# An MLP phase with a top-k search on VectorE: order of SyncE's work in a slot, and the search's due time

## The chip, the cores and the metric

The kernel runs on one core of one Trainium2 chip. Its time is the device time of one execution in microseconds (us); of three runs the median is 1968.33 us (1966.95 to 1973.69). The core's engines work on their own instruction streams and wait for one another through semaphores: TensorE (PE) multiplies matrices, VectorE (DVE), ScalarE (ACT) and GpSimd (POOL) do elementwise work, SyncE (SP) only issues transfers.

## The reference, cut to what matters

2 x 1024 tokens of width 512 go through causal attention, a gated FFN with dequantised weights (1792 inner columns), an MLP that keeps of each row the half of 1376 gate values that is largest in magnitude, and the same FFN again, each with a layer norm before and a residual behind:

```python
x = x + attn(_layernorm(x), ...)
x = x + ffn(_layernorm(x), ...)            # silu(x @ gate) * (x @ up) @ down
s = silu(_layernorm(x) @ w_gate.T)         # I = 1376
_, idx = top_k(-abs(s), 688)               # the 688 smallest of each row
s = s.at[rows, idx].set(0.0)
x = x + (s * (_layernorm(x) @ w_up.T)) @ w_down.T
x = x + ffn(_layernorm(x), ...)
```

## The kernel before, in words

Three phases follow one another: projections, attention, and from about 675 us on the MLP phase (`phase_mlp`), the only one that the change touches. It works on 8 chunks of 256 tokens (two tiles of 128). Every product is made of three fp16 products, of high and low parts.

`mlp_order` lists the stages: for each chunk `f1` (first FFN, 14 slots), `gates` (8 units: gate and up columns for one tile each), `down` (8 units) and `f2` (second FFN, 14 slots), interleaved so that an FFN of another chunk mostly stands between a chunk's gates and its down. Between `gates` of chunks 1, 4 and 7 and the down stage behind them (of chunks 0, 3 and 6) stands none. A slot is one FFN block or one unit on TensorE, and what the other engines do beside it. Each engine has its own stream in the same order of slots, and inside a slot a fixed order; nothing is reordered at run time.

The top-k of chunk k is a search on VectorE for a threshold: 31 trials (items 0 to 30; L1651 counts tile 0 on VectorE, L1587 tile 1 on ScalarE) and 18 finishing items (31 to 48) that make a 0/1 mask `kept` for each tile: counts (L1686), ties (L1692), a running sum (scan, L1696), and two combinations (L1698, L1701). `mlp_stages` spreads the items over the slots between `gates` k and `down` k. Each slot earns a budget, the largest rate that any chunk still open needs to be done in time; an item goes into the slot when at least half its cost is there. The due time of chunk k is in this line: the slots left before `down` k, without the last two.

```python
ahead = [(l, d) for q, _slot, l, d in own[n:] if q < at["down", k]][:-2]
```

From the slot n in which a tile's last item falls, the rest of its way is fixed: GpSimd multiplies the products `pp` by the mask in halves (L1463) in slots n and n+1, ScalarE copies the high part (L1615) in n+1, GpSimd makes the low part in halves (L1469) in n+2 and n+3, and SyncE transposes the result (L1416, `turn_masked`) in n+3. `product_tk` of `down` k waits for that transpose.

Beside this runs the row path of the next stage: statistics on VectorE (L1279 to L1285), `rstd` on GpSimd (L1271), `d_xn` on VectorE (L1292), a high half on ScalarE (L1304) and low halves on GpSimd (L1308), and two row transposes on SyncE (L1317, `shift`). In a gates stage statistics stand in unit 2, `d_xn` in 3, L1304 in 4, the rest in 5.

SyncE also loads weights into a ring of four buffers: gate weights (L1398, `load_g`; those of units 6 and 7 in unit 3, once unit 3 is done) and down weights (L1407, `load_d`; for these three down stages the first two in unit 5 and the others in unit 7, once units 5 and 7 are done). SyncE's stream waits in order, so what stands behind a wait goes out later.

Inside a slot GpSimd does: low part of `h` (L1453), `rstd`, row halves, masks, masked low parts. ScalarE, in an FFN slot: SiLU (L1593), a trial, high part of `h` (L1598), more trials, L1304, L1615. VectorE: `h` (L1708) or the gate product (L1716), residual adds (L1726), statistics, `d_xn`, search items.

Of the kernel before, what the change touches and what calls it, by code (L numbers as in the profile page):

```python
# [54 lines left out]
def wait(eng, sem, value):  # L55

    if isinstance(value, int) and value <= 0:
        return
    eng.wait_ge(sem, value)
# [1130 lines left out]
def phase_mlp(nc, ident, w_gate, w_up, w_down, wgu_scr, wd_scr, x1_scr, out):  # L1190
# [18 lines left out]
    with ExitStack() as ctx:  # L1209
# [161 lines left out]
        o_st = sem("o_st")  # L1371

        stages = mlp_stages(NC, GU, DU, TPC, RING, DG, XR)
        first = stages[0].use

# [6 lines left out]
        @block.sync  # L1382
        def _(sp):
            def load_x(c):
                if c >= XR:
                    sp.wait_ge(o_st, 16 * (c - XR + 1))
                sp.dma_start(X[:, c % XR, :, :], x1_scr[c * CW:(c + 1) * CW, :].rearrange("(t p) d -> p t d", p=P)
                             ).then_inc(x_in[c % XR], 16)

            def load_g(k, f):  # L1390
                c, m, r = f // 2, f % 2, f % RING
                if f >= RING:
                    wait(sp, gm_ok, GU * k + TPC * (c - 1))
                elif k == 1:
                    wait(sp, gm_ok, TPC * ((f + RING) // 2 + 1))
                elif k > 1:
                    wait(sp, dm_ok, DU * (k - 2) + DG + f + 1)
                sp.dma_start(ring[r][:, 0:2 * KB * TKW], wgu_scr[m, c].rearrange("p a k w -> p (a k w)")  # L1398
                             ).then_inc(ring_in[r], 16)

            def load_d(k, d):
                if k + 1 < NC:
                    wait(sp, gm_ok, GU * (k + 1) + TPC * (3 + d // 2))
                else:
                    wait(sp, dm_ok, DU * (k - 1) + DG + d + 1)
                full = min(DB, TKB - 1 - DB * d)
                sp.dma_start(ring[d][:, 0:full * 2 * D].rearrange("p (j w) -> p j w", j=full),  # L1407
                             wd_scr[DB * d:DB * d + full].rearrange("j p a d -> p j (a d)")).then_inc(ring_in[d], 16)
                if full < DB:
                    sp.dma_start(ring[d][0:ROWS_LAST, full * 2 * D:(full + 1) * 2 * D],  # L1410
                                 wd_scr[TKB - 1, 0:ROWS_LAST].rearrange("p a d -> p (a d)")).then_inc(ring_in[d], 16)

            def turn_masked(k, t):
                sp.wait_ge(pad_ok, 4 + TPC * k + t + 1)
                sp.wait_ge(ml_ok, 2 * (TPC * k + t + 1))
                sp.dma_start_transpose(turned[k % 2][:, t, :, :], halves[k % 2][:, t, :, :].rearrange("p a n -> p (a n)")  # L1416
                                       ).then_inc(mt_in[t], 16)

            def store(s):

                sp.wait_ge(xa_ok, TPC * (s.user + 1))
                sp.dma_start(out[s.c * CW:(s.c + 1) * CW, :].rearrange("(t p) d -> p t d", p=P),
                             X[:, s.c % XR, :, :]).then_inc(o_st, 16)

            for c in range(XR):
                load_x(c)
            for f in range(RING):
                load_g(0, f)
            for s in stages:
                for slot in s.slots:  # L1430
                    for u, t in slot.shifts:
                        norms[u.name].shift(sp, u, t)
                    for k, t in slot.masked_turns:
                        turn_masked(k, t)
                    for k, f in slot.gate_loads:
                        load_g(k, f)
                    for k, d in slot.down_loads:
                        load_d(k, d)
                    for done in slot.stores:
                        store(done)  # L1440
                    for c in slot.refills:
                        load_x(c)
            store(stages[-1])
            sp.wait_ge(o_st, 16 * NC)
# [392 lines left out]
def mlp_stages(NC, GU, DU, TPC, RING, DG, XR):  # L1837
# [8 lines left out]
    at = {(s.kind, s.c): n for n, s in enumerate(stages)}  # L1846
# [37 lines left out]
    for s, after in zip(stages, stages[1:] + [None]):  # L1884
# [6 lines left out]
        elif s.kind != "gates":  # L1891
# [11 lines left out]
    own = [(p, slot, spans[s.kind], evictions[s.kind] + 700 * len(slot.taken) + 1800 * len(slot.stats)  # L1903
            + 1100 * len(slot.scaled))
           for p, s in enumerate(stages[first:last], first) for slot in s.slots]
    items = [(k, n) for k in range(NC) for n in range(len(costs))]
    budget = 0
    for n, (p, slot, span, duty) in enumerate(own):
        rate = 0
        for k in range(NC):  # L1910
            ahead = [(l, d) for q, _slot, l, d in own[n:] if q < at["down", k]][:-2]
            left = sum(costs[item] for c, item in items if c <= k)
            if left and ahead:
                rate = max(rate, (left + sum(d for _l, d in ahead)) / sum(l for l, _d in ahead))
        budget = min(budget + span * rate - duty, 6000)
        while items and p > at["gates", items[0][0]]:
            k, item = items[0]
            left = sum(q < at["down", k] for q, _slot, _l, _d in own[n:])
            if budget < costs[item] // 2 and left > 3:
                break  # L1920
            slot.items.append(items.pop(0))
            budget -= costs[item]
# [62 lines left out]
```

## Time and profile before

| what | value |
|---|---|
| median of 3 runs | 1968.33 us |
| profiled execution, its own time | 1973.73 us |
| its span | 1971.9 us |
| busy: TensorE, VectorE, ScalarE, GpSimd | 93%, 73%, 52%, 39% of the span |
| mean granted TensorE clock | 0.977 of full speed |

A row of the timeline gives start, duration, engine, line, operation and tiles; in brackets stands how long the engine was idle before it, and what released it. A row that merges several instructions says so (x12). The MLP phase takes the span from about 675 us to the end.

### The profile page before, as it was taken

Reading aid. Unit: us, or ns where it says so; the run is one execution under the profiler, and the core shown is the slowest. Engines: PE = TensorE matmul, PEld = TensorE weight load, DVE = VectorE, ACT = ScalarE, POOL = GpSimd, SP = SyncE. Lnnn points to the kernel's source line nnn. Section 1 sums busy time; section 2 is a strip of 40 time slices with the busy share of each in tenths; the row PEclk is TensorE's granted clock in tenths of the full one; section 3 lists DMA queues with packets and bytes.
Section 4 is the critical chain, followed back from the end, with each engine's and each line's share of the span. In section 5 each row is a group of like instructions: output and inputs, shape, how many; then the busy total and the mean of one; then the engine's idle time right before and its main releaser. Section 6 shows DMA issues by size and latency. Waiting matters only on the chain.

```text
span 1971.9 us, 39587 instructions
## 1 busy us (share of the span) xinstructions
PE 1837.5 (93%) x14968; PEld 1123.6 (57%) x14968; DVE 1430.5 (73%) x2798; ACT 1031.7 (52%) x1888; POOL 762.1 (39%) x922
## 2 busy tenths in 40 slices
PE   7998888898899798999999999999999999989979
PEld 3443333333333475775776776666776766747746
DVE  6567778788882313987888988887888789869821
ACT  4234677777785122654654645535546546536411
POOL 4685756566762111223215124132151151322331
PEclk9998899999999898999999999999999999999989
DMA  7864544555434604106131331225142142071010
GB/s 236 236 198 141 151 118 122 139 149 159 147 112 125 218 1 126 12 12 176 49 126 42 90 125 42 90 75 144 57 122 73 40 133 73 12 201 34 12 40 12
DMA packets 217133, 205.70 MB, mean 104 GB/s; under 512 B 136400, under 2 KB 173264, under 8 KB 216992
## 3 DMA queue, kind: packets, MB, share of 16 engines
q1 hardware_dynamic: 210992, 187.77, 33.5%
q0 software_dynamic: 4272, 12.91, 2.0%
q10 hardware_dynamic: 1728, 3.15, 0.4%
q8 instruction: 87, 1.43, 0.3%
q14 instruction: 54, 0.44, 0.1%
HBM read 147.39 MB, written 33.62 MB: 92 GB/s over the span
## 4 chain that ended last, share of the span: by engine, by line
PE 53%; DVE 5%; POOL 3%; issue 2%; DMA 2%; ACT 1%; SPq 0%; DVEq 0%; ACTq 0%
PE acc L1517 13%; PE ga L1507 13%; PE ub L1507 13%; PE acc L1550 5%; PE ga L1535 5%; PE ub L1535 5%; POOL pp L1463 1%; DVE kept L1701 1%; DMA ring<-wd_scr 1%; DMA ring<-wgu_scr 1%; POOL ax L1469 1%; DVE kept L1698 1%; DVE kept L1696 0%; POOL lohi L1453 0%; POOL rstd_f L1271 0%
## 5 line engine op out<-in xcount | busy, mean ns | idle before, releaser
L1453 POOL TENSOR_TENSOR lohi<-h,lohi 128x256 f16<-128x256 f32 x224 | 177.0, 790 | 732.5 <-ACT lohi L1598 732.3
L1587 ACT ACTIVATE kept<-ax,T 128x1376 f16<-128x1376 f32 x248 | 357.3, 1441 | 138.8 <-DVE T L1659 134.8
L1651 DVE TENSOR_SCALAR_CACHE_REDUCE junk<-ax,T 128x1376 f16<-128x1376 f32 x248 | 406.1, 1638 | 0.9
L1067 ACT ACTIVATE pr<-s 128x512 f32<-128x512 f32 (+2 forms) x640 | 320.6, 554 | 97.7 <-PE s L956 77.2
L649 DVE TENSOR_REDUCE mx<-s 128x2 f32<-128x1024 f32 (+2 forms) x300 | 320.0, 1114 | 67.2 <-PE s L628 35.2
L1507 PE MATMUL ga<-xT_f,w_gate 128*128 128x256 f16 x2688 | 333.4, 274 | 11.8 <-DVE h L1708 7.6
L1507 PE MATMUL ub<-xT_f,w_up 128*128 128x256 f16 x2688 | 333.9, 275 | 0.0
L1517 PE MATMUL acc<-w_down,lohi 128*128 128x512 f16 x1344 | 326.4, 379 | 2.1 <-POOL lohi L1453 2.0
L1507 PEld LDWEIGHTS ga<-xT_f,w_gate 128*128 128x128 f16 x2688 | 263.2, 98 | 88.1 <-DVE h L1708 13.3
L1507 PEld LDWEIGHTS ub<-xT_f,w_up 128*128 128x128 f16 x2688 | 264.9, 99 | 32.3
L1708 DVE SCALAR_TENSOR_TENSOR h<-ub,g 128x256 f32<-128x256 f32 x224 | 94.1, 420 | 183.7 <-ACT g L1593 183.6
L1517 PEld LDWEIGHTS acc<-w_down,lohi 128*128 128x128 f16 x1344 | 131.1, 98 | 118.5 <-POOL lohi L1453 4.1
L1593 ACT ACTIVATE g<-ga 128x256 f32<-128x256 f32 x224 | 84.4, 377 | 192.3 <-PE ub L1507 191.8
L968 PE MATMUL po<-pr,Va 128*32 128x512 f32 (+3 forms) x1536 | 164.1, 508 | 0.2 <-ACT pr L1067 0.2
L950 PE MATMUL s<-Q,K 49*128 49x512 f16 (+3 forms) x768 | 127.1, 340 | 31.8 <-ACT pr L1067 16.9
L1598 ACT ACTIVATE lohi<-h 128x256 f16<-128x256 f32 x224 | 91.5, 408 | 109.2 <-DVE h L1708 75.0
L1535 PE MATMUL ga<-ring,xT_g 128*128 128x344 f16 x768 | 125.5, 314 | 10.3 <-DMA ring<-wgu_scr 8.8
L1550 PE MATMUL acc<-ring,pp 128*128 128x512 f16 (+1 forms) x528 | 122.4, 390 | 13.0 <-DMA ring<-wd_scr 7.6
L950 PEld LDWEIGHTS s<-Q,K 49*128 49x128 f16 x768 | 37.4, 94 | 154.3 <-ACT pr L1067 135.8
L1535 PE MATMUL ub<-ring,xT_g 128*128 128x344 f16 x768 | 123.0, 310 | 0.6 <-DMA ring<-wgu_scr 0.6
L628 PE MATMUL s<-K,Q 48*128 48x512 f16 (+2 forms) x720 | 109.9, 336 | 8.4 <-DVE mx L649 4.4
L1659 DVE TENSOR_SCALAR T<-T,pat,nextb 128x1 int32<-128x1 int32 x496 | 112.7, 269 | 0.0
(179 smaller groups left out, 2659.5 us busy)
## 6 DMA issues: line engine op xcount, KB each, us to landing
ring<-wgu_scr SPq DMA_DIRECT2D x64, 688.0 KB, 5.4
ring<-wd_scr SPq DMA_DIRECT2D x24, 768.0 KB, 6.2
wgu_scr<-tk_h POOLq DMA_DIRECT2D x32, 172.0 KB, 2.7
q_scr<-qk_h SPq DMA_DIRECT2D x16, 256.0 KB, 2.6
k_scr<-qk_h SPq DMA_DIRECT2D x16, 256.0 KB, 4.5
v_scr<-v_f SPq DMA_DIRECT2D x16, 256.0 KB, 5.3
Q<-q_scr SPq DMA_DIRECT2D x64, 64.0 KB, 2.1
K<-k_scr SPq DMA_DIRECT2D x64, 64.0 KB, 2.1
```

Source lines behind the costliest of these rows:

```text
L649: self.nc.vector.tensor_reduce(dst.rearrange("p (t j) -> p t j", t=NT)[:, :, p0:p1], scores.rearrange("p t (j k) -> p t j k", k=w), AX.X, ...
L950: mm = nc.tensor.matmul(o[t], K[i][rows, p, kb * P:(kb + 1) * P], Q[i][rows, p, f * BANK + lo:(f + 1) * BANK], start=True, stop=not diag)
L968: mm = nc.tensor.matmul(po[32 * j:32 * j + 32, lo:BANK], Va[i][:, kb, j, :], pr[:, g % NPR, j, 0:BANK - lo], start=(kb == 0), stop=(g + 1 ...
L1067: nc.scalar.activation(pr[:, g % NPR, NP * t + p0:NP * t + p1, 0:w], scores, ACT.Exp, scale=SCALE).then_inc(e2_ok, 1)
L1453: nc.gpsimd.tensor_tensor(hT[j % 2][:, 1, :], h[j % 2][:, :], hT[j % 2][:, 0, :], ALU.subtract).then_inc(hl_ok, 1)
L1507: m = nc.tensor.matmul(bank[:, 0:CW], w[:, a, k, j * P:(j + 1) * P], norm.xT[:, b, k, :], start=(n == 0), stop=(n == len(ops) - 1))
L1517: m = nc.tensor.matmul(acc(s, t)[:, :], hT[j % 2][:, a, t * P:(t + 1) * P], w_down[:, b, j, :], start=(j == 0 and a == 0 and b == 0), stop ...
L1535: mm = nc.tensor.matmul((ga, ub)[m][v % 2][:, 0:TKW], norms["g"].xT[:, a, kb, t * P:(t + 1) * P], wr[:, b, kb, :], start=(n == 0), stop=(n ...
L1550: m = nc.tensor.matmul(acc(s, t)[:, :], turned[k % 2][0:w, t, a * TKB + j, :], wr[:, b, :], start=(j == 0 and a == 0 and b == 0), stop=(j ...
L1587: nc.scalar.activation(kept[0][:, :], ax[k % 2][:, 1, 0:I_TK], ACT.Sign, scale=-1.0, bias=TF[:, 1:2], accum_out=cnt[:, 1:2]).then_inc(c1_o ...
L1651: nc.vector.tensor_scalar(junk[:, :], ax[k % 2][:, 0, 0:I_TK], TF[:, 0:1], -float(KZERO), ALU.is_lt, ALU.add, accum_out=cnt[:, 0:1]).then_ ...
L1659: nc.vector.tensor_scalar(T[:, t:t + 1], T[:, t:t + 1], pat[:, t:t + 1], nextb[:, i:i + 1], ALU.bitwise_xor, ALU.bitwise_xor).then_inc(u_o ...
```

## The change

Two edits. On SyncE, in each slot, the transposes of masked products (`turn_masked`) move behind the loads of gate and down weights; row transposes stay first. In `mlp_stages` the due time of a search leaves out the last three slots before `down` k and not the last two.

```diff
--- before.py
+++ after.py
@@ -1430,12 +1430,12 @@
                 for slot in s.slots:
                     for u, t in slot.shifts:
                         norms[u.name].shift(sp, u, t)
-                    for k, t in slot.masked_turns:
-                        turn_masked(k, t)
                     for k, f in slot.gate_loads:
                         load_g(k, f)
                     for k, d in slot.down_loads:
                         load_d(k, d)
+                    for k, t in slot.masked_turns:
+                        turn_masked(k, t)
                     for done in slot.stores:
                         store(done)
                     for c in slot.refills:
@@ -1908,7 +1908,7 @@
     for n, (p, slot, span, duty) in enumerate(own):
         rate = 0
         for k in range(NC):
-            ahead = [(l, d) for q, _slot, l, d in own[n:] if q < at["down", k]][:-2]
+            ahead = [(l, d) for q, _slot, l, d in own[n:] if q < at["down", k]][:-3]
             left = sum(costs[item] for c, item in items if c <= k)
             if left and ahead:
                 rate = max(rate, (left + sum(d for _l, d in ahead)) / sum(l for l, _d in ahead))
```

SyncE's written-out stream is the same row for row in both kernels. The others differ; three places follow. On VectorE, `gates` of chunk 1, from the statistics in unit 2 on, first of the kernel before, then of the changed one (`kept1` is the mask of tile 1, `pp1` the gate products of chunk 1):

```order
L1277 MEMSET carrier_f1 128x1
L1279 BN_STATS stats_f1<-X 128x6 x2
L1281 MEMSET carrier_f1 128x1
L1283 BN_AGGR mv_f1<-stats_f1 128x2 x2
L1285 TENSOR_SCALAR rstd_f1<-mv_f1 128x2
L1689 TENSOR_SCALAR nties<-nlow 128x1
L1716 SCALAR_TENSOR_TENSOR pp1<-ub1,g1 128x344
L1292 TENSOR_SCALAR d_xn<-X,mv_f1,rstd_f1 128x512 x2
L1692 TENSOR_SCALAR junk<-ax0,thr 128x1376
L1716 SCALAR_TENSOR_TENSOR pp1<-ub0,g0 128x344
L1696 SCALAR_TENSOR_TENSOR kept1<-junk 128x1376
L1698 SCALAR_TENSOR_TENSOR kept1<-kept1,nties,junk 128x1376
```

Here the scan (L1696) is the eleventh row, behind `d_xn`. The same place of the changed kernel:

```order
L1277 MEMSET carrier_f1 128x1
L1279 BN_STATS stats_f1<-X 128x6 x2
L1281 MEMSET carrier_f1 128x1
L1283 BN_AGGR mv_f1<-stats_f1 128x2 x2
L1285 TENSOR_SCALAR rstd_f1<-mv_f1 128x2
L1696 SCALAR_TENSOR_TENSOR kept1<-junk 128x1376
L1716 SCALAR_TENSOR_TENSOR pp1<-ub1,g1 128x344
L1292 TENSOR_SCALAR d_xn<-X,mv_f1,rstd_f1 128x512 x2
L1716 SCALAR_TENSOR_TENSOR pp1<-ub0,g0 128x344
L1698 SCALAR_TENSOR_TENSOR kept1<-kept1,nties,junk 128x1376
```

The scan has moved ahead: it stands between the statistics and the gate product ahead of `d_xn`.

On GpSimd, `gates` of chunk 4, from the masks of tile 0 of chunk 3 to its tile 1 (`d_xs` are the row halves):

```order
L1463 TENSOR_TENSOR pp<-pp,kept 128x688 x2
L1468 MEMSET ax 128x32
L1469 TENSOR_TENSOR ax<-pp,ax 128x688
L1271 TENSOR_TENSOR rstd_f<-rstd_f,d_neghalf 128x2
L1469 TENSOR_TENSOR ax<-pp,ax 128x688
L1308 TENSOR_TENSOR d_xs<-d_xn,d_xs 128x512 x2
L1463 TENSOR_TENSOR pp<-pp,kept 128x688 x2
L1468 MEMSET ax 128x32
L1469 TENSOR_TENSOR ax<-pp,ax 128x688 x2
```

One low-part half stands ahead of `rstd` and one behind it. The same place of the changed kernel:

```order
L1463 TENSOR_TENSOR pp<-pp,kept 128x688
L1453 TENSOR_TENSOR lohi<-h,lohi 128x256
L1463 TENSOR_TENSOR pp<-pp,kept 128x688
L1468 MEMSET ax 128x32
L1469 TENSOR_TENSOR ax<-pp,ax 128x688 x2
L1271 TENSOR_TENSOR rstd_f<-rstd_f,d_neghalf 128x2
L1463 TENSOR_TENSOR pp<-pp,kept 128x688
L1308 TENSOR_TENSOR d_xs<-d_xn,d_xs 128x512 x2
L1463 TENSOR_TENSOR pp<-pp,kept 128x688
L1468 MEMSET ax 128x32
L1469 TENSOR_TENSOR ax<-pp,ax 128x688 x2
```

Both low-part halves of tile 0 (L1469) now stand ahead of `rstd` (L1271), and the first mask half of tile 1 (L1463) ahead of the row halves (L1308). `gates` of chunk 7 changes likewise; in that of chunk 1 only the latter moves.

On ScalarE, `f2` of chunk 1, slots 3 to 5, around the high part of tile 1's masked products (L1615):

```order
L1593 ACTIVATE g<-ga 128x256
L1598 ACTIVATE lohi<-h 128x256
L1587 ACTIVATE kept,cnt<-ax,T 128x1376
L1304 ACTIVATE d_xs<-d_xn 128x2x512
L1593 ACTIVATE g<-ga 128x256
L1587 ACTIVATE kept,cnt<-ax,T 128x1376
L1598 ACTIVATE lohi<-h 128x256
L1615 ACTIVATE ax<-pp 128x1376
L1593 ACTIVATE g<-ga 128x256
```

Between the row copy (L1304) and L1615 stands the next slot's SiLU, trial and high part. The same place of the changed kernel:

```order
L1593 ACTIVATE g<-ga 128x256
L1598 ACTIVATE lohi<-h 128x256
L1587 ACTIVATE kept,cnt<-ax,T 128x1376
L1304 ACTIVATE d_xs<-d_xn 128x2x512
L1615 ACTIVATE ax<-pp 128x1376
L1593 ACTIVATE g<-ga 128x256
L1587 ACTIVATE kept,cnt<-ax,T 128x1376
L1598 ACTIVATE lohi<-h 128x256
```

L1615 now stands right behind the row copy.

## Rows read from the trace of the kernel before

**Rows 1.** view of waits, TensorE: line, releaser: us in total, times, longest

```profile
PE ga L1535 <- DMA ring<-wgu_scr: 8.8, 3, 3.4
...
PE acc L1550 <- DMA ring<-wd_scr: 7.6, 4, 2.8
...
PE ub L1535 <- DMA ring<-wgu_scr: 0.6, 1, 0.6
```

**Rows 2.** busy times by stretch (us; instructions; PEclk is the granted clock)

```profile
780.00:900.00 120.00, 120.00 (x913) 89.16 (x912) 103.48 (x255) 71.01 (x127) 31.62 (x38) 1.00 0.15 41
...
1175.00:1215.00 40.00, 36.72 (x276) 27.25 (x275) 33.64 (x68) 20.29 (x35) 23.58 (x21) 0.96 0.41 120
...
1300.00:1356.00 56.00, 49.41 (x288) 28.15 (x286) 41.75 (x80) 22.70 (x35) 19.66 (x15) 0.97 0.59 159
...
1720.00:1776.00 56.00, 49.59 (x289) 28.62 (x287) 35.25 (x75) 22.51 (x35) 17.25 (x13) 0.94 0.70 183
...
1880.00:1912.00 32.00, 21.84 (x98) 10.36 (x99) 7.08 (x16) 3.12 (x5) 6.47 (x8) 0.88 0.25 62
```

**Rows 3.** timeline, gates stage of chunk 4: start us, us, engine, line [idle before]

```profile
1318.13 1.31 POOL L1271 TENSOR_TENSOR rstd_f<-rstd_f,d_neghalf 128x2 f32<-128x2 f32 x1 [7.06 <-DVE rstd_f L1285]
...
1319.41 1.49 POOL L1469 TENSOR_TENSOR ax<-pp,ax 128x688 f16<-128x688 f32 x1
...
1321.30 2.76 SPq L1416 DMA_TRANSPOSE pp<-ax  x1
...
1324.11 1.04 SPq L1398 DMA_DIRECT2D ring<-wgu_scr  x2
...
1327.32 2.11 DVE L1701 SCALAR_TENSOR_TENSOR kept<-ax,thr,kept 128x1376 f16<-128x1376 f32 x1
...
1329.26 1.91 PE L1535 MATMUL ga<-ring,xT_g 128*128 128x344 f16 x12 [3.44 <-DMA ring<-wgu_scr]
...
1331.63 6.44 SPq L1407 DMA_DIRECT2D ring<-wd_scr  x4
...
1336.98 4.05 PE L1550 MATMUL acc<-ring,pp 128*128 128x512 f16 x18
...
1343.62 6.61 PE L1550 MATMUL acc<-ring,pp 128*128 128x512 f16 x22 [2.59 <-DMA ring<-wd_scr]
```

**Rows 4.** timeline, gates stage of chunk 7 and the down stage behind it

```profile
1744.85 3.23 PE L1535 MATMUL ga<-ring,xT_g 128*128 128x344 f16 x12 [3.29 <-DMA ring<-wgu_scr]
...
1760.49 12.23 PE L1550 MATMUL acc<-ring,pp 128*128 128x512 f16 x48 [2.82 <-DMA ring<-wd_scr]
```

**Rows 5.** groups by line, the MLP phase: count, busy us, mean ns

```profile
L1308 POOL TENSOR_TENSOR d_xs<-d_xn,d_xs 128x512 f16<-128x512 f32 x42 | 61.7, 1477 | 42.1 <-ACT d_xs L1304 42.1
...
L1463 POOL TENSOR_TENSOR pp<-pp,kept 128x688 f32<-128x688 f32 x32 | 47.4, 1491 | 11.5 <-DVE kept L1701 11.5
```

**Rows 6.** timeline, `f2` of chunk 1 and `f1` of chunk 7

```profile
1201.78 1.35 ACT L1615 ACTIVATE ax<-pp 128x1376 f16<-128x1376 f32 x1 [3.34 <-POOL pp L1463]
...
1203.91 1.89 PE L1507 MATMUL ga<-xT_f,w_gate 128*128 128x256 f16 x12 [2.61 <-DVE h L1708]
...
1596.69 1.47 PE L1507 MATMUL ga<-xT_f,w_gate 128*128 128x256 f16 x12 [1.17 <-DVE pp L1716]
```

**Rows 7.** timeline, before the last down stage

```profile
1880.16 11.07 SPq L1416 DMA_TRANSPOSE pp<-ax  x2
...
1884.66 3.50 PE L1550 MATMUL acc<-ring,pp 128*128 128x512 f16 x9 [4.80 <-issue]
```

**Rows 8.** timeline, gates stage of chunk 1

```profile
905.27 2.80 SPq L1416 DMA_TRANSPOSE pp<-ax  x1
...
912.82 1.91 PE L1535 MATMUL ga<-ring,xT_g 128*128 128x344 f16 x12 [2.10 <-DMA ring<-wgu_scr]
```

**Rows 9.** timeline, `f1` of chunk 6: scan and `rstd`

```profile
1447.18 3.02 DVE L1696 TENSOR_TENSOR_SCAN kept<-junk 128x1376 f16<-128x1376 f16 x1
...
1447.35 3.34 POOL L1271 TENSOR_TENSOR rstd_f<-rstd_f,d_neghalf 128x2 f32<-128x2 f32 x1 [0.57 <-DVE rstd_f L1285]
```


## The prediction

> **What bounds the kernel now.** I read the list of what TensorE waited for, then busy times by stretch, then the timeline around each long wait. TensorE is busy through nearly the whole MLP phase: it never stops from 780 to 900 us, with VectorE at 103.48 of 120 us (86%) [rows 2]. So only TensorE's stops and the stretches in which its clock is down can be won. Its stops there are few: 8.8 and 0.6 us for gate weights into the ring and 7.6 for the down weights [rows 1], 4.80 before the last down stage [rows 7], and some for `h`, the longest 2.61 [rows 6]. They stand where a chunk's search ends. The clock falls from 2.4 to 1.2 GHz behind such stops: (1 - granted clock) x length gives 1.6 us in the stretch 1175 to 1215, 1.7 in 1300 to 1356, 3.4 in 1720 to 1776 and 3.8 in 1880 to 1912 [rows 2].
>
> The chain at the worst place, the gates stage of chunk 4, which ends at 1336.98 us [rows 3]: GpSimd's `rstd` (L1271) idles 7.06 us for VectorE's statistics. The second half of the masked low part (L1469) stands behind it on GpSimd and runs at 1319.41; SyncE's transpose (L1416) waits for that and holds SyncE from 1321.30 for 2.76 us; the gate weights behind it on SyncE go out at 1324.11, and TensorE, free at 1325.82, gets them at 1329.26.
>
> **The reordering on SyncE by itself.** Written out, SyncE's stream is the same in both kernels, instruction for instruction: under the new plan the masked transposes reach a slot that holds loads, and the new order inside a slot puts them where they stood. I cost it at nothing. What changes is VectorE, ScalarE and GpSimd: the search of five chunks (0, 2, 3, 6, 7) now takes one slot less, and masks and masked parts move one slot earlier there, and for tile 1 of chunk 5.
>
> **Gates stages of chunks 4 and 7, gate weights.** The masked low part moves from unit 2 to unit 1 and stands ahead of `rstd`, so SyncE's transpose no longer hangs on the statistics. The loads then wait only for unit 3. Units 4 and 5 are 48 matmuls of about 0.146 us, 7.0 us, so unit 3 ended at 1318.8; a load takes 5.15 us (1324.11 to 1329.26) and lands at 1324.0, before 1325.82. Chunk 4 gets 3.44 + 0.6 = 4.0 us back, chunk 7 gets 3.29 [rows 1, 3, 4]. Bounds: all of it, or half if the transpose, now issued while the first pair of loads is in flight, holds SyncE longer than 2.76 us.
>
> **The same stages, down weights.** Here something is late next. SyncE loads them behind two row transposes, which need GpSimd's row halves (L1308). GpSimd now runs the first mask half of tile 1 ahead of those, and the mask waits for the end of the search (L1701, which ended at 1329.43 [rows 3]). I put that end 4 us earlier, 1325.5. Then 1.5 for the mask, 3.0 for two row halves [rows 5] and 1.4 for the last transpose: the loads go out at 1331.4, as before (1331.63). But TensorE is now there 4.0 us sooner, 1333.0 instead of 1336.98. Landing took no more than 5.35 us [rows 3], so TensorE waits about 3.8 to 4.4, I take 4.1, instead of the 2.59 us (chunk 7: 2.82) that it waited for the third load after the first two [rows 3, 4]. That third load, released by unit 7, took 6.6 us (1336.98 to 1343.62); after unit 7 at 1333.0 it is there at 1339.6, before TensorE is through with the first two (1337.1 + 4.05), so the two waits don't add up. Cost +1.5 and +1.3; bounds -2.8 (this wait goes too) and +2.6 each.
>
> **FFN stages after a search.** In `f2` of chunk 1 ScalarE waited 3.34 us for a mask half (L1463) before it could do the next SiLU, and TensorE stood 2.61 us [rows 6]. The mask half moves to a slot without a row half, so at least 1.48 of the 3.34 go [rows 5], and in which ScalarE first copies the rows (L1304), so more of it is covered. I take 2.1 of the 2.61 back. In `f1` of chunk 7 the wait of 1.17 for a gate product held up in the same way goes [rows 6], as the first mask half is ready some 2 us sooner; the bound is 0 for both.
>
> **The last down stage.** TensorE finished its FFN at 1879.86 and waited 4.80 us for the transpose issued at 1880.16 [rows 7]. Mask and low part move one slot; a slot is 30 matmuls, 120.00 / 913 x 30 = 3.94 us [rows 2]. Issued at 1876.2 and landed 4.5 later, 1880.7, it leaves 0.9 to wait: -3.9. Bounds -4.8 and -2.
>
> **A loss: the gates stage of chunk 1.** The masks of tile 0 keep their slots, so the masked low part still stands behind `rstd`; and the scan (L1696) of tile 1 moves to right behind the statistics. In `f1` of chunk 6 that order is already there: the scan began at 1447.18, `rstd` at 1447.35, and `rstd` lasted 3.34 us, to 0.49 past the scan's end (1450.20) [rows 9]; without the scan it would need about those 0.5. So 2.8 us are added ahead of the transpose issued at 905.27, and the gate weights, 2.10 us late before [rows 8], come 4.9 late: +2.8 (bounds 0 and +4.5). The Trainium skill (SBUF — State Buffer, Who interferes with whom) says that a VectorE instruction with two SBUF inputs and a GpSimd instruction reading SBUF exclude each other for the whole instruction, whichever started first going on. The trace agrees (`rstd` ends right behind the scan); by that rule alone `rstd` could also come first, and the loss would be near 0.
>
> **Clock.** Where a stop goes, the fall behind it goes: 1.6 (1175 to 1215), 1.7 (half of 3.4, chunk 7) and 1.7 of the 3.8 around 1884; the rest belongs to stops that stay [rows 2]. The longer stop in chunk 1 may bring a fall, 1.7 at even odds, +0.9. Together -4.1 (bounds 0 and -8). Not each stop has a fall: 2.10 us at 912.82 had none in its block of 1.91 us, while 2.82 at 1760.49 had 48 matmuls in 12.23 us instead of some 10.8 at 4.05 / 18 [rows 3, 4, 8]. The Trainium skill (TensorE: Matmul & The Clock Gate, What's actually happening) calls the number of slow matmuls run-variable; by that the sum without any clock term is -8.9.
>
> **Sum.** -4.0 + 1.5 - 3.3 + 1.3 - 2.1 - 1.2 - 3.9 + 2.8 - 4.1 = -13.0 us against the profiled execution (1973.7 us, span 1971.9). That is 5.4 us above the median; I set the difference against the median: 1968.3 - 13.0 = 1955.3 us.
>
> **Rivals.** Differences within 0.3%, 5.9 us, are no change.
> - The gate-weight waits only become down-weight waits. For: the row transposes now hang on the end of the search. Against: the loads went out no later in my count. Chunks 4 and 7 then bring nothing (4.5 less) and their clock stays (1.7 less): -6.8, 1961.5 us.
> - The down-weight waits shrink as well, since all work on GpSimd comes sooner. Against: the mask ahead of the row halves. Two times 4.1 us and two clock falls of 1.7 more: -24.6, 1943.7 us.
> - VectorE becomes the bound: five searches squeezed by one slot each, on an engine at 86%, whose idle time is partly waiting inside a trial. If it has no room, TensorE waits a slot in each, 5 x 3.94 = 19.7: +6.7, 1975.0 us, slower. It decides once TensorE shows waits for `h` in stretches like 780 to 900, where it now has none [rows 2]. Against: the squeeze is one slot in 33 to 39, 3%, against 14% idle.
> - The plan's items move in the list but not in time, because VectorE waits for gate products anyway: no gain, 1968 us. Against: L1701 stands behind two waits at most.
>
> **How the numbers follow.** Chances: forecast 0.60 (1949 to 1962 by itself), waits moved to the down weights 0.17, more gained 0.10, VectorE the bound 0.07, nothing moved 0.06. The range 1944 to 1968 holds the first two and most of the third. Faster: most of 0.60, half of 0.17, and 0.10, some 0.75; same 0.17; slower 0.08.
>
> **What would show it.** Right: no wait for gate weights in the gates stages of chunks 4 and 7, one of 4 us for the down weights behind each, under 1 us before the last down stage, no 2.6 us stop in `f2` of chunk 1, and in chunk 1's gates stage an `rstd` of over 3 us with a wait near 5. Wrong: waits for `h` spread over the search stretches, or the gate weights still behind the transpose.

## The result, and the profile after

The changed kernel takes 1954.88 us (median of 6 runs, 1947.72 to 1961.3), the kernel before beside it 1968.26 (1966.95 to 1976.41): ratio 0.9924, 95% interval [0.9898, 0.995] (the quotient of the two medians is 0.9932). The forecast was 1955.3. The profiled execution of after took 1961.3 us, span 1959.5, which is 12.4 less than before's span.

That 12.4 is not all the change's. In before the MLP phase (the first `L1507` matmul of `f1` of chunk 0) starts at 683.87 us, in after at 681.43, and nothing ahead of it was touched. So 2.4 us lie outside, and the phase itself went from 1288.0 to 1278.1 us: 10.0 less. Below, the phase of single profiled executions is compared, since it leaves that scatter out; falls of the clock inside the phase, which differ from one execution to the next (last section), stay in it.

What TensorE waited for, after (line, releaser: us in total, times, longest):

```profile
PE acc L1517 <- POOL lohi L1453: 6.2, 4, 2.6
PE acc L1550 <- DMA ring<-wd_scr: 5.9, 3, 2.6
PE ga L1535 <- DMA ring<-wgu_scr: 5.1, 1, 5.1
...
PE acc L1550 <- issue: 1.2, 1, 1.2
```

Against [rows 1], three waits for gate weights of 8.8 us became one of 5.1, in the gates stage of chunk 1; chunks 4 and 7 have none. The down weights still cost 5.9, and the first row is new in size. In the same view of before it reads:

```profile
PE acc L1517 <- POOL lohi L1453: 2.0, 4, 0.9
```

Gates stage of chunk 4, after, and the down stage behind it, answering [rows 3] (timeline):

```profile
1306.63 2.94 POOL L1469 TENSOR_TENSOR ax<-pp,ax 128x688 f16<-128x688 f32 x2
...
1311.81 6.67 SPq L1416 DMA_TRANSPOSE pp<-ax  x1
1318.30 0.69 POOL L1271 TENSOR_TENSOR rstd_f<-rstd_f,d_neghalf 128x2 f32<-128x2 f32 x1 [8.72 <-DVE rstd_f L1285]
...
1318.89 1.38 SPq L1398 DMA_DIRECT2D ring<-wgu_scr  x2
...
1325.04 1.49 POOL L1463 TENSOR_TENSOR pp<-pp,kept 128x688 f32<-128x688 f32 x1 [6.05 <-DVE kept L1701]
1326.49 2.27 POOL L1308 TENSOR_TENSOR d_xs<-d_xn,d_xs 128x512 f16<-128x512 f32 x2
...
1327.67 2.60 SPq L1317 DMA_TRANSPOSE xT_f<-d_xs  x2
1330.32 3.46 SPq L1407 DMA_DIRECT2D ring<-wd_scr  x4
...
1335.29 8.97 PE L1550 MATMUL acc<-ring,pp 128*128 128x512 f16 x33 [2.44 <-DMA ring<-wd_scr]
```

The masked low parts (L1469) run 12 us ahead of `rstd` now, the transpose (L1416) is over at 1318.48, and the second gate loads go out at 1318.89 instead of 1324.11. What is late next is the down weights: the row halves (L1308) stand behind the mask of tile 1 (L1463), which waited for the search.

Gates stage of chunk 1, after, answering [rows 8]:

```profile
900.59 3.02 DVE L1696 TENSOR_TENSOR_SCAN kept<-junk 128x1376 f16<-128x1376 f16 x1
...
900.75 3.33 POOL L1271 TENSOR_TENSOR rstd_f<-rstd_f,d_neghalf 128x2 f32<-128x2 f32 x1 [8.31 <-DVE rstd_f L1285]
904.06 1.49 POOL L1469 TENSOR_TENSOR ax<-pp,ax 128x688 f16<-128x688 f32 x1
...
905.62 2.72 SPq L1416 DMA_TRANSPOSE pp<-ax  x1
...
913.50 3.60 PE L1535 MATMUL ga<-ring,xT_g 128*128 128x344 f16 x12 [5.06 <-DMA ring<-wgu_scr]
```

`rstd` takes 3.33 us beside the scan, where it takes 0.69 with no scan beside it (gates stage of chunk 4 above, 1318.30 us; in before also here, at 903.04). Everything behind it is late, and TensorE's first 12 matmuls after the stop take 3.60 us instead of 1.91.

`f2` of chunk 0, after: a stop that the forecast did not have.

```profile
1047.90 3.37 DVE L1696 TENSOR_TENSOR_SCAN kept<-junk 128x1376 f16<-128x1376 f16 x1
...
1048.36 3.87 POOL L1308 TENSOR_TENSOR d_xs<-d_xn,d_xs 128x512 f16<-128x512 f32 x1
...
1052.24 2.78 POOL L1469 TENSOR_TENSOR ax<-pp,ax 128x688 f16<-128x688 f32 x1
1054.98 2.01 POOL L1453 TENSOR_TENSOR lohi<-h,lohi 128x256 f16<-128x256 f32 x1
...
1057.05 1.47 PE L1517 MATMUL acc<-w_down,lohi 128*128 128x512 f16 x6 [2.61 <-POOL lohi L1453]
```

The scan moved one slot forward, into the slot of the second row half. The row half (3.87 us here, 1.15 in the slot before) and the masked low part are drawn out beside VectorE, and the low part of `h` (L1453), which TensorE needs, queues behind both. `f1` of chunk 6 shows the same stop, 2.61.

The last down stage, after, answering [rows 7]:

```profile
1872.86 2.10 PE L1550 MATMUL acc<-ring,pp 128*128 128x512 f16 x9 [1.15 <-issue]
```

Busy times by stage, after, whole stages this time (length, PE, PEld, DVE, ACT, POOL busy with counts, granted clock, DMA share, GB/s): chunk 1 gates and down 0; `f2` 0; `f2` 1; chunk 4 gates and down 3; `f1` 6; chunk 7 gates and down 6.

```profile
884.68:939.58 54.90, 48.18 (x271) 27.30 (x270) 36.08 (x72) 21.85 (x33) 18.52 (x14) 0.94 0.57 160
1022.39:1077.93 55.54, 52.57 (x410) 39.77 (x408) 48.94 (x96) 26.68 (x49) 32.53 (x26) 1.00 0.30 81
1177.61:1233.04 55.43, 52.90 (x410) 39.60 (x408) 48.73 (x115) 33.47 (x59) 25.55 (x26) 1.00 0.30 87
1302.11:1351.97 49.86, 46.84 (x271) 26.67 (x270) 35.46 (x75) 22.16 (x34) 14.90 (x14) 0.97 0.67 177
1434.78:1491.70 56.92, 53.95 (x411) 40.15 (x408) 48.82 (x96) 26.48 (x49) 32.58 (x26) 0.97 0.33 91
...
1715.21:1764.51 49.30, 46.68 (x271) 26.78 (x270) 35.74 (x75) 22.62 (x35) 15.28 (x14) 0.97 0.68 185
```

The same stages of before had 50.12, 55.65, 57.80, 53.62, 54.60 and 54.75 us; that of chunk 4 in full:

```profile
1302.06:1355.68 53.62, 47.03 (x271) 26.59 (x270) 39.73 (x79) 22.32 (x34) 18.38 (x14) 0.97 0.61 165
```

The length less PE's busy time is idle time; a higher busy time for the same matmuls is the lower clock. In after the idle time of chunk 4's stages is 3.0 us (before: 53.62 - 47.03 = 6.6).

### The profile page after: what moved, and what is told of

It is laid out like the page before. It is cut to its first block, busy times and chain, and to the rows that moved or that the text cites. A ratio compares the mean times of both kernels' runs of the same rounds, so it can differ in the third digit from the quotient of the medians.

```text
span 1959.5 us, 39587 instructions
## 1 busy us (share of the span) xinstructions
PE 1834.5 (94%) x14968; PEld 1124.2 (57%) x14968; DVE 1426.4 (73%) x2798; ACT 1030.8 (53%) x1888; POOL 754.4 (39%) x922
## 3 DMA queue, kind: packets, MB, share of 16 engines
q10 hardware_dynamic: 1728, 3.15, 0.4%
q8 instruction: 87, 1.43, 0.3%
## 4 chain that ended last, share of the span: by engine, by line
PE 55%; DVE 4%; POOL 3%; DMA 1%; issue 1%; ACT 1%; SPq 0%; DVEq 0%; ACTq 0%
PE acc L1517 14%; PE ga L1507 13%; PE ub L1507 13%; PE ga L1535 5%; PE ub L1535 5%; PE acc L1550 5%; DVE junk L1651 1%; DMA pp<-ax 1%; POOL lohi L1453 1%; POOL pp L1463 1%; POOL d_xs L1308 1%; POOL rstd_f L1271 1%; POOL ax L1469 1%; DVE kept L1701 0%; DVE junk L1686 0%
## 5 line engine op out<-in xcount | busy, mean ns | idle before, releaser
L1453 POOL TENSOR_TENSOR lohi<-h,lohi 128x256 f16<-128x256 f32 x224 | 171.8, 767 | 729.8 <-ACT lohi L1598 729.5
L1507 PE MATMUL ga<-xT_f,w_gate 128*128 128x256 f16 x2688 | 333.1, 274 | 7.2 <-DVE h L1708 3.2
L1507 PE MATMUL ub<-xT_f,w_up 128*128 128x256 f16 x2688 | 332.6, 274 | 0.0
L1507 PEld LDWEIGHTS ga<-xT_f,w_gate 128*128 128x128 f16 x2688 | 263.8, 98 | 82.6 <-DVE h L1708 5.7
L1507 PEld LDWEIGHTS ub<-xT_f,w_up 128*128 128x128 f16 x2688 | 264.3, 98 | 31.6
```

Of the source, the lines that this page charges most:

```text
L1453: nc.gpsimd.tensor_tensor(hT[j % 2][:, 1, :], h[j % 2][:, :], hT[j % 2][:, 0, :], ALU.subtract).then_inc(hl_ok, 1)
L1507: m = nc.tensor.matmul(bank[:, 0:CW], w[:, a, k, j * P:(j + 1) * P], norm.xT[:, b, k, :], start=(n == 0), stop=(n == len(ops) - 1))
```

## The experiments

The "lead" of a search is the number of last slots before `down` k that its due time leaves out: two is the old pace, three the new one. All are timed beside the kernel before on the same chip, in 5 rounds. That kernel's own median was 1967.17 us beside runs 1, 2, 4 and 5, 1965.7 beside 3, 6, 7 and 8, and 1967.28 beside 9 and 10, so runs are compared by their ratios. "Phase" is the MLP phase of one profiled execution (span less the start of the first `L1507` matmul); the columns behind it are lengths of stages in us: "g1 d0" is the gates stage of chunk 1 with the down stage of chunk 0, and so on; "end" runs from the end of down 6 to the start of the last `f2`.

| kernel | median us | ratio to before [95%] | phase | g1 d0 | f2 0 | f2 1 | g4 d3 | f1 6 | g7 d6 | end |
|---|---|---|---|---|---|---|---|---|---|---|
| before | 1968.26 | 1 | 1288.0 | 50.1 | 55.7 | 57.8 | 53.6 | 54.6 | 54.8 | 137.1 |
| after | 1954.88 | 0.9924 [0.9898, 0.995] | 1278.1 | 54.9 | 55.5 | 55.4 | 49.9 | 56.9 | 49.3 | 132.7 |
| 1 pace, old SyncE order | 1968.33 | 1.0005 [0.9986, 1.0025] | 1287.4 | 53.9 | 57.0 | 55.4 | 54.9 | 57.2 | 53.3 | 132.7 |
| 2 chunk 0 at two | 1952.11 | 0.9922 [0.9896, 0.9947] | 1272.2 | 50.4 | 57.1 | 55.4 | 49.6 | 55.5 | 49.3 | 132.7 |
| 3 low parts first | 1952.99 | 0.9928 [0.9912, 0.9944] | 1271.2 | 50.8 | 57.0 | 55.4 | 49.7 | 55.5 | 49.3 | 131.9 |
| 4 lead of four | 1969.04 | 1.0007 [0.999, 1.0023] | 1287.4 | 53.2 | 58.0 | 53.9 | 53.6 | 59.1 | 51.2 | 133.0 |
| 5 before, low parts first | 1954.81 | 0.9938 [0.9918, 0.9958] | 1273.4 | 50.1 | 55.6 | 57.8 | 48.4 | 54.6 | 47.9 | 135.6 |
| 6 row halves first | 1952.08 | 0.9927 [0.9899, 0.9954] | 1274.4 | 55.3 | 55.5 | 55.4 | 47.7 | 57.2 | 47.9 | 131.9 |
| 7 both | 1942.41 | 0.9873 [0.9859, 0.9888] | 1266.8 | 48.3 | 55.5 | 55.4 | 48.0 | 57.2 | 48.4 | 131.9 |
| 8 both, mixed leads | 1949.42 | 0.9924 [0.9905, 0.9944] | 1272.2 | 50.0 | 57.2 | 55.3 | 48.4 | 57.2 | 49.5 | 132.0 |
| 9 both, FFN lows later | 1946.0 | 0.989 [0.9871, 0.9908] | 1264.3 | 48.5 | 54.2 | 56.0 | 47.9 | 54.1 | 47.8 | 133.0 |
| 10 lead of four, turns later | 1957.25 | 0.9952 [0.9933, 0.997] | 1274.0 | 48.0 | 58.1 | 53.9 | 48.9 | 59.2 | 47.6 | 132.3 |

**1. The new pace with SyncE's old order.**

```diff
+                    for k, t in slot.masked_turns:
+                        turn_masked(k, t)
                     for k, f in slot.gate_loads:
...
                     for k, d in slot.down_loads:
                         load_d(k, d)
-                    for k, t in slot.masked_turns:
-                        turn_masked(k, t)
```

> The new pace with SyncE's old order inside a slot (masked transposes ahead of the ring loads). My theory: the reorder costs and brings nothing against the kernel before, but the new pace needs it. Without it the transpose of tile 1 stands ahead of the second pair of down weights in chunks 0, 3 and 6 and holds SyncE 3 to 8 us (7.98 us in the changed kernel, where it stands behind them), so that pair goes out 3 to 8 us late, of which TensorE has some 2 to 4 to spare: 1 to 4 us lost in each of three down stages, 1958 to 1967 us, 1961 likeliest. The transpose of tile 0 ahead of the first pair of gate weights costs them some 1.8 us, with 3 us to spare: nothing. Rival: the order inside a slot does nothing here either, 1955 us, and the waits for down weights stay as in the changed kernel (2.4 and 2.6 us, 0.8 in chunk 0).

All of the gain goes, more than I had put on it, though only two of the three down stages lose. SyncE and TensorE in the down stage of chunk 3, this kernel:

```profile
1326.85 1.12 SPq L1407 DMA_DIRECT2D ring<-wd_scr  x2
1331.27 4.74 SPq L1416 DMA_TRANSPOSE pp<-ax  x1
1336.06 1.10 SPq L1407 DMA_DIRECT2D ring<-wd_scr  x2
```

```profile
1341.41 4.02 PE L1550 MATMUL acc<-ring,pp 128*128 128x512 f16 x10 [4.04 <-DMA ring<-wd_scr]
```

The transpose goes between the two pairs of down weights, and the second pair makes TensorE stop 4.04 us (2.28 in chunk 6, none in chunk 0, none in after). The two stages are 5.0 and 4.0 us longer than in after: the stops and, for the rest, the clock (0.94 there instead of 0.97). So the new pace needs the new order. The new order alone does nothing: in the plan of the kernel before no slot holds both a masked transpose and a load, and SyncE's stream written out with the new order and the old pace is that of before, row for row.

**2. Chunk 0 at the old pace.**

```diff
-... < at["down", k]][:-3]
+... < at["down", k]][:-3 if k else -2]
```

> The changed kernel, but chunk 0's search keeps the old pace (two slots' lead); the plan of all other chunks is the same. My theory: the scan behind the statistics in the gates stage of chunk 1 costs the changed kernel 3.0 us of waiting for gate weights and some 1.8 more in clock; both go, the wait there is 2.1 again, and the time is 4.8 us under the changed kernel, 1950 us. Rival: the longer wait there only took the place of another one behind it (a down-weight wait), and the time stays at 1955.

```profile
911.61 1.91 PE L1535 MATMUL ga<-ring,xT_g 128*128 128x344 f16 x12 [2.33 <-DMA ring<-wgu_scr]
...
920.21 4.04 PE L1550 MATMUL acc<-ring,pp 128*128 128x512 f16 x18 [1.43 <-DMA ring<-wd_scr]
```

The wait there is 2.33 us instead of 5.06 and the two stages are 4.5 us shorter, 54.9 to 50.4, near the 4.8 expected. But only 1.8 us of that is idle time, because the waits for down weights grew from 0.81 to 2.03 us (1.43 and 0.60), as the rival has it in part; the other 2.7 us are the clock. The times cannot show it: 0.9922 and 0.9924 with intervals of 0.0025 to either side. That the loss in chunk 1 comes from chunk 0's pace is shown by the profile alone. The plan of every other chunk is the same in both.

**3. Masked low parts ahead of `rstd` on GpSimd, in the changed kernel.**

```diff
+                    for k, t, half in slot.masked_lows:
+                        masked_low(k, t, half)
                     for u in slot.stats:
                         norms[u.name].on_pool(pool, u)
...
-                    for k, t, half in slot.masked_lows:
-                        masked_low(k, t, half)
```

> The changed kernel, but GpSimd does the masked low parts of a slot ahead of the slot's rstd; in the new plan only the gates stage of chunk 1 has both in one slot. Theory: the transpose no longer hangs on the scan and the statistics, and the wait of 5.1 us for gate weights there goes; but the down weights stay behind the row halves, which stand behind the mask of tile 1 (search end 909.95), go out at 916.3 as now and land at 921.2, while TensorE would be there at 915.4. So 5 to 6 us of waiting for gate weights become 5 to 6 of waiting for down weights, and the time stays near the changed kernel's, 1951 to 1955 us. Rival: the whole stop goes with its clock, 8 us less, 1947.

The time fits. The edit also puts masked low parts ahead of a slot's row halves and masks, in all stages; the wait before the last down stage, 1.15 us in after, is gone. In the gates stage of chunk 1 there is no wait for gate weights left, and the stop has moved:

```profile
924.50 5.80 PE L1550 MATMUL acc<-ring,pp 128*128 128x512 f16 x19 [4.28 <-DMA ring<-wd_scr]
```

4.28 for down weights stand in place of 5.06 and two of 0.8. The stages are 4.1 us shorter all the same: 2.4 us less idle, the rest clock. One late load gave way to the next, only in part.

**4. A lead of four.**

```diff
-... < at["down", k]][:-3]
+... < at["down", k]][:-4]
```

> The changed kernel with a lead of four slots for all searches. My theory (TensorE's stops hang on where the masked parts stand against the statistics and the row halves, VectorE has room): in the gates stages of chunks 1, 4 and 7 the masked low part of tile 0 stands ahead of the statistics and the masks of tile 1 ahead of the row halves, the wait of 5.1 for gate weights and those of 2.4 and 2.6 for down weights shrink under 1 us each, with their clock 8 to 14 us less: 1941 to 1947 us. Rival: VectorE is the bound once five searches are squeezed by one more slot; TensorE then waits for h in the search stretches, and the time is 1955 to 1965.

Neither had it: no gain over the kernel before, and not for want of VectorE in the first place (run 10). No wait for gate weights over 0.3 us is left, and the first down weights are under 2.1 us late, but with four slots the transpose of tile 1 falls into unit 6, ahead of the loads of unit 7, and stops TensorE 3.28, 4.11 and 3.40 us for the second pair:

```profile
1320.38 1.12 SPq L1407 DMA_DIRECT2D ring<-wd_scr  x2
1321.85 7.26 SPq L1416 DMA_TRANSPOSE pp<-ax  x1
1329.15 1.10 SPq L1407 DMA_DIRECT2D ring<-wd_scr  x2
```

```profile
1334.79 5.53 PE L1550 MATMUL acc<-ring,pp 128*128 128x512 f16 x17 [4.11 <-DMA ring<-wd_scr]
```

**5. The kernel before, with the edit of 3.**

> The kernel before, but GpSimd does the masked low parts of a slot ahead of the slot's rstd (L1271). Old pace, old order on SyncE. My theory (the gate weights hung on GpSimd's order, not on the pace of the search): the waits for gate weights in the gates stages of chunks 1, 4 and 7 (2.10, 3.44 and 3.29 us) go, the row transposes no longer run beside those loads and hold SyncE some 3 us less, so that the down weights come no later against TensorE: 8.8 us less, 1 to 5 more with the clock; last down stage unchanged at 4.8. 1954 to 1958 us, as much as the whole change. Rival: the pace itself is what helps; the waits move to the down weights and the time is within 3 us of before, 1965 to 1968.

As expected: 0.9938, no wait for gate weights at all, and a phase 14.6 us shorter than before's, where the change won 10.0. Of those 4.6 us more, idle time is 1.2 and the clock 3.4, in one execution of each; by their ratios the two kernels are equal. In the gates stage of chunk 4 GpSimd, SyncE and TensorE show:

```profile
1297.51 2.94 POOL L1469 TENSOR_TENSOR ax<-pp,ax 128x688 f16<-128x688 f32 x2
```

```profile
1306.93 1.04 SPq L1398 DMA_DIRECT2D ring<-wgu_scr  x2
```

```profile
1322.22 4.00 PE L1550 MATMUL acc<-ring,pp 128*128 128x512 f16 x17 [1.47 <-DMA ring<-wd_scr]
```

So in the gates stages the pace was not needed: the masked low part had only to stand ahead of `rstd`. The pace is worth something outside them: `f2` 1 stays as long as before here, and the wait before the last down stage shrinks only from 4.80 to 3.30 us, against 1.15 with the pace. Those 1.5 us were not expected: the edit also lets the low part of tile 0 go ahead of a mask half (1.49 us) there.

**6. Row halves ahead of the mask of tile 1, in gates stages.**

```diff
+                    early = s.slots[n + 1].shifts if s.kind == "gates" and n + 1 < len(s.slots) else []
-                    for u, t in slot.shifts:
+                    for u, t in early if s.kind == "gates" else slot.shifts:
                         norms[u.name].low_half(pool, u, t)
```

> The changed kernel, but in gates stages GpSimd does the row halves (L1308) ahead of the first mask half of tile 1, which waits for the end of the search. Theory (the waits for down weights in chunks 4 and 7 hang on that mask standing ahead of the row halves): the rows are there at 1324.3 instead of 1326.5, the loads go out 2.2 us earlier, and the waits of 2.44 and 2.62 us shrink to 0.2 to 0.6 each; nothing in chunk 1, whose gate weights are late as before. 4 us less, and up to 3 more with the clock: 1948 to 1951. Rival: the loads are held by the ring (units still using the buffers) or by landing time, the waits stay over 2 us, 1955.

The waits for down weights in chunks 4 and 7 fall from 2.44 and 2.62 to 0.80 and 0.82:

```profile
1331.48 4.06 PE L1551 MATMUL acc<-ring,pp 128*128 128x512 f16 x18 [0.80 <-DMA ring<-wd_scr]
...
1340.51 4.69 PE L1551 MATMUL acc<-ring,pp 128*128 128x512 f16 x21 [1.12 <-DMA pp<-ax]
```

A wait of 1.1 for the masked product of tile 1 comes behind each (in after 0.58 in chunk 3, none in chunk 6). The stages get 2.2 and 1.4 us shorter, of which idle time is only 0.85 and 0.35; the rest is the clock (1.00 instead of 0.97). The place of the wait is shown; the time, 1952.1, is 1 us outside the theory's range, and its interval holds the rival's 1955 too.

**7. Both, 3 and 6.**

> The changed kernel with both of the other edits: masked low parts ahead of rstd, and row halves ahead of the mask of tile 1. Theory: in chunk 1 the wait for gate weights goes (5.1) and the down weights go out some 4 us earlier than now, so that at most 1 to 3.4 us of it comes back as a wait for them; chunks 4 and 7 as with the row halves alone. Together 9 to 14 us under the changed kernel: 1941 to 1946. Rival: each late load only gives way to the next one, and the time is over 1950.

1942.41 us, ratio 0.9873 [0.9859, 0.9888]: faster than both kernels, its interval clear of after's. Chunk 1's stages fall from 54.9 to 48.3, with a wait of 2.17 for down weights left there, and the granted clock is 1.00 in all three gates and down stages. Chunk 7 is not as with the row halves alone: its down weights come 1.66 and 0.91 late, as much as in after (2.62), and what its stages gain on after (49.3 to 48.4) is the clock.

```profile
913.26 4.04 PE L1551 MATMUL acc<-ring,pp 128*128 128x512 f16 x18 [2.17 <-DMA ring<-wd_scr]
```

**8. Both, with a lead of three only for chunks 2, 5 and 7.**

```diff
-... < at["down", k]][:-3]
+... < at["down", k]][:-(3 if k in (2, 5, 7) else 2)]
```

> As the kernel with both edits, but a lead of three slots only for chunks 2, 5 and 7 (whose ends lie in f2 of chunk 1, f1 of chunk 7 and ahead of the last down stage), two for the others. Theory: it keeps what the new pace won in FFN stages and at the end (waits of some 1 us where the kernel before had 2.6, 1.7 and 4.8), and in the gates stages what GpSimd's order wins by itself (down-weight waits of 3.4, 1.5 and 1.6): some 17 us under the kernel before, 1948 to 1953. Rival: chunk 6 and chunk 1 shift with the rates of the chunks behind them and bring stops of their own; then no better than either edit alone, 1955.

The time is in the range, but the kernel is slower than 7. `f2` of chunk 0 stops 3.15 us for the low part of `h`, and the second down weights of chunk 6 come 2.41 late. In the plan the rate is the largest that any chunk still to come asks for, so a lead set for one chunk moves the searches ahead of it as well: the masks of chunk 6 come one slot earlier than with the old pace, though its own lead is two. That is the rival's mechanism; its time did not come.

**9. Both, and in FFN stages a slot's masked low parts behind the next slot's low part of `h`.**

```diff
+                    held, lows = lows, slot.masked_lows
+                    if s.kind not in ("f1", "f2") or n == len(s.slots) - 1:
+                        held, lows = held + lows, []
+                    for k, t, half in held:
```

> The kernel with both edits on GpSimd, and in FFN stages a slot's masked low parts one slot later, behind the next slot's low part of h (L1453). Theory (the waits of 2.61 us in f2 of chunk 0 and f1 of chunk 6, which the new pace brought, come from that low part queuing behind a row half and a masked low part that run beside the scan): the low part starts 2.7 us sooner, both waits shrink under 0.7 us, and the time is 4 us under the kernel with both edits (0.9873 of before), 1938 us or 0.985 to 0.986. Rival: h itself is late because VectorE does the scan first; then the waits stay at 2.6 and the time at 0.987.

Half right. Both stops of 2.61 are gone, but a few blocks later one of 1.2 for `h` comes in each:

```profile
1057.45 1.48 PE L1512 MATMUL ga<-xT_f,w_gate 128*128 128x256 f16 x12 [1.22 <-DVE h L1713]
```

`f2` 0 and `f1` 6 are 1.4 and 3.1 us shorter than in 7 (1.4 each in idle time, the rest the clock), `f2` 1 and the end 0.6 and 1.1 longer. By time it can't be told from 7 (0.989 and 0.9873, the intervals overlap), and the gain forecast is not there.

**10. A lead of four, masked transposes behind the next slot's loads in gates stages.**

```diff
+                    held, turns = turns, slot.masked_turns
+                    if s.kind != "gates" or n == len(s.slots) - 1:
+                        held, turns = held + turns, []
+                    for k, t in held:
+                        turn_masked(k, t)
```

> The lead of four slots, but in gates stages SyncE does a slot's masked transposes behind the next slot's ring loads. Theory (a lead of four lost its gain because the transpose of tile 1 came to stand ahead of the second pair of down weights): the waits of 3.3, 4.1 and 3.4 us for them go to under 1 us each, with some clock; 8 to 14 us under the lead of four, 1955 to 1960. Rival (VectorE has no room for four): the waits for h and gate products in FFN stages cost what was lost, and the time stays over 1964.

```profile
1328.97 4.05 PE L1554 MATMUL acc<-ring,pp 128*128 128x512 f16 x18 [1.31 <-DMA ring<-wd_scr]
1334.11 3.45 PE L1554 MATMUL acc<-ring,pp 128*128 128x512 f16 x15 [1.09 <-DMA ring<-wd_scr]
```

The theory holds: 1957.25 us, the phase 13.4 us shorter than in 4, and the waits for the second pair are 1.09 in chunk 3 and none in the others. So it was the transpose's place, in the main, that took the gain of a lead of four. A price of the faster pace in FFN stages shows beside it: `f2` 0 and `f1` 6 take 2.6 and 2.2 us longer than with three (by idle time alone 0.6 and 2.9 longer; the clock makes up the difference either way).

## Why the prediction was right, and where not

The number was right, and the mechanism in the gates stages; but the profile's 12.4 us are 10.0 in the phase and 2.4 ahead of it, and the 10.0 are not made of the terms that I summed. Split by TensorE's own busy and idle time (the length of a stage less PE's busy time), idle fell from 49.3 to 40.0 us in the phase, busy time from 1238.8 to 1238.1.

- **The sum without the clock, -8.9 forecast, -9.25 measured as idle time.** Right as a sum, by errors that cancel.
- **Gate weights of chunks 4 and 7, -4.0 and -3.3.** Right; the waits are 0. The transpose held SyncE 6.67 us instead of 2.76 with loads in flight ahead of it, the case that I had as a bound, but it ended at 1318.48, just ahead of unit 3's end.
- **Down weights there, 4.1 each forecast.** The right place and the right cause (the mask ahead of the row halves, shown by run 6), but 2.44 and 2.62 measured. Mis-sized were the row halves, 2.27 us for two where I had 3.0, and the search's end, 1324.96 for 1325.5; so the loads went out at 1330.32 and not 1331.4, and they landed 5.0 us after that. The waits that stood there before were 2.59 and 2.82, so the terms +1.5 and +1.3 came out at -0.2 each. The idle time of the stages fell 3.6 and 3.8 us where the two terms gave 2.5 and 2.0.
- **`f2` of chunk 1, -2.1; `f1` of chunk 7, -1.2.** Measured in idle time: -0.8 and -1.7, so the first was put too high and the second too low. The two waits of [rows 6] are gone, but waits of 1.14, 0.60 and 0.61 stand in `f2` of chunk 1 instead.
- **The last down stage, -3.9.** 4.80 became 1.15, -3.65: right.
- **Chunk 1, +2.8.** The wait grew by 2.96, for the reason given: the scan ran first and `rstd` took 3.33. The case that `rstd` goes first did not come. Run 2 shows the cause, and run 3 that another stop lay behind it.
- **Left out: `f2` of chunk 0 and `f1` of chunk 6.** I had no term for them. They are the same event as in chunk 1, a scan moved beside work of GpSimd, and cost 0.4 and 1.3 us more idle time. [Rows 9] had shown what a scan does to GpSimd, and the plan where it would stand.
- **The clock, -4.1.** This step failed. Busy time in the phase fell by 0.7 us. The three falls that I counted out did go: in `f2` 1 (1.6 us less busy), one of two in chunk 7 (1.7 less), and the one at the last down stage (its first nine matmuls took 2.10 us instead of 3.50). What I put at +0.9 on the other side was far more: 2.7 for the fall in chunk 1, 1.0 for a new one in `f1` 6, and a longer fall ahead of the last `f2`, behind a stop of 3.95 us that both kernels have (granted clock 0.66 from 1892 to 1907 in after, 0.77 from 1907 to 1922 in before). The Trainium skill (TensorE: Matmul & The Clock Gate, What's actually happening) calls the number of slow matmuls at a kernel's start run-variable. These traces agree for stops inside a kernel: the stop of 2.61 us in `f2` of chunk 0 left the granted clock of that stage at 1.00 in after and at 0.97 in run 2, which has the same plan there. The sum without a clock term, -8.9, was nearer to the phase's -10.0 than the -13.0 on record.
- **SyncE's order at nothing.** True: with the old pace the new order leaves the stream as it was. But run 1 shows that the whole gain of the new pace hangs on it.

Of the rivals, the waits for down weights neither took over those for gate weights nor shrank by much (2.44 and 2.62 us, 2.59 and 2.82 before), and the plan's items did move in time (the search of chunk 3 ends at 1324.96, 1329.43 before). The rival of a bound VectorE had nothing for it: from 780 to 900 us TensorE has no stop in after either, with VectorE at 105.79 us (103.48 before, [rows 2]).

Why the median came out at the forecast is partly luck. The phase gives 10.0 us, the medians 13.4, and the interval of the ratio is some 5 us to either side. The -13.0 on record lies near the medians only with its clock term of -4.1, of which the profiled pair shows 0.7.

## What to carry to other kernels

Where an in-order queue (SyncE, GpSimd) carries work for several consumers, ask for each instruction what it waits for, and put those that wait long behind those that are due soon: one reorder on GpSimd (run 5) was worth as much as a new pace and a new SyncE order together. A stop removed is worth only its distance to the next late transfer, so list the next two before you sum, and look where else the same move of the plan lands. Forecast idle time and clock apart, and compare a phase, not the whole span, when the effect is under 1%.

## What the hardware did unexpectedly

The part ahead of the MLP phase is the same program in all twelve kernels, and took 672.2 to 687.2 us. The two ends, run 3 and run 4:

```profile
0.00:687.20 687.20, 601.34 (x6168) 259.51 (x6169) 480.53 (x587) 402.18 (x775) 400.24 (x553) 0.96 0.55 160
```

```profile
0.00:672.20 672.20, 589.35 (x6168) 255.39 (x6168) 480.78 (x587) 402.23 (x775) 400.26 (x553) 0.98 0.57 163
```

The busy time of VectorE, ScalarE and GpSimd is the same within 0.3 us; PE's is 12 us more (its weight loads 4 more), at a lower granted clock. 0.04 of 687 less 0.02 of 672 is 14 us, about the 15 between them. This scatter is larger than the change's whole effect.

The same holds for a single stop: `f2` of chunk 0 with its 2.61 us took 55.5 us in after, 6 and 7, and 57.0 to 57.1 in 1, 2 and 3; `f1` of chunk 6 took 56.9 to 57.2 in after, 1, 6 and 7, and 55.5 in 2 and 3. A fall of the clock behind it costs some 1.5 us. After and run 2 have the same plan from chunk 1 on, and opposite falls in these two stages.

One masked transpose held SyncE 2.72 us where no load had just gone out (gates stage of chunk 1, after), and 4.74 (run 1), 7.26 (run 4) and 7.98 us (gates stage of chunk 4, after) right behind ring loads.
